# Delta-rule attention and a quantized linear layer on eight cores: other slots for the recurrence's steps, earlier key taps, another moment for the residual load

### What is the reference?

```python
xn = layernorm(x)
q, k, v = (silu(causal_conv1d(xn @ W, w, b, taps=4)) for each of q, k, v)   # 16 heads of 32
q = l2norm(q) / sqrt(32);  k = l2norm(k)
gate = xn @ Wg;  beta = sigmoid(xn @ Wb)
for t in range(T):                       # per head, state S is 32 x 32
    err = (v[t] - k[t] @ S) * beta[t]
    S = S + outer(k[t], err)
    o[t] = q[t] @ S
o = o * rsqrt(mean(o * o) + 1e-5) * nw * silu(gate)
x = x + layernorm(o @ Wo)
xd, wd = fp6_grid(layernorm(x)), fp6_grid(weight)   # blocks of 32, each with a scale
x = x + layernorm(xd @ wd.T + bias)
```

### What does the change do?

The step of the recurrence becomes an item of its own in the plan ("@"). Slots 6 to 9, those of the grams, hold no step; four slots of the y and f products hold two steps, each followed by a quarter of a product in place of a half, and the slots that had no item now have one. ScalarE follows the same assignment. ScalarE also makes the first tap of the key's first half in slot 0 (it was slot 1), and that of the second half at the end of slot 0 (it was slot 2), ahead of the first copy of u; both squares of o come in slot 0. The residual rows of group g are loaded once the inverse of group g+2 has begun, in place of once group g's output is gated. GpSimd scales the first half of y ahead of the key norms.

```diff
-        plan = ("k1.0 k1.1 q0.0", "q0.1", "beta",
-                "", "q1.0 q1.1", "v0.0",
+        plan = ("@ k1.0 k1.1 q0.0", "@ q0.1", "@ beta",
+                "@ q1.0", "@ q1.1", "@ v0.0",
                 "gram0 v0.1", "gram1 v1.0", "gram2 v1.1",
-                "gram3 g0.0", "y0.0", "y0.1",
-                "y1.0", "", "y1.1 d0 d1 g0.1",
-                "f0.0", "f0.1", "f1.0",
-                "x0 x1", "f1.1", "g1.0",
-                "g1.1 k0.0", "k0.1", "")
+                "gram3 g0.0", "@ y0.a @ y0.b", "@ y0.c y0.d",
+                "@ y1.a @ y1.b", "@ y1.c", "@ y1.d d0 d1 g0.1",
+                "@ f0.a @ f0.b", "@ f0.c f0.d", "@ f1.a @ f1.b",
+                "@ x0 x1", "@ f1.c f1.d", "@ g1.0",
+                "@ g1.1 k0.0", "@ k0.1", "@")
...
+        def steps_in(body, slot):
+            counts = [items.split().count(STEP) for items in plan_of(body)]
+            return range(sum(counts[:slot]), sum(counts[:slot + 1]))
...
-                        sp.wait_ge(gated.sem, gated.after(g, NT))
+                        sp.wait_ge(inv_begun.sem, inv_begun.after(g + 2, 1))
...
+                for slot in range(3 * NC):
+                    steps = iter(steps_in(i, slot))
+                    for item in plan_of(i)[slot].split():
+                        if item == STEP:
+                            k = next(steps)
+                            if "back" in stages:
+                                (read_state, solve, update)[k % 3](g1, k // 3)
+                        elif runs(item.split(".")[0], i):
+                            products = part_of(item, i)
+                            if products:
+                                weave(products)
...
-                    for item, at in enumerate((1, 2, 3, 5, 7, 9)):
+                    for item, at in enumerate((0, -1, 3, 5, 7, 9)):
                         if n == at:
                             first_tap(g0, item)
...
-                    if n in (0, 1):
-                        square_o(g2, n)
+                    if n == 0:
+                        for h in range(NT):
+                            square_o(g2, h)
...
+                for slot in range(3 * NC):
+                    for k in steps_in(i, slot):
                         if rec:
-                            step(g1, c)
-                        if rec and n == 2:
-                            move_o(g1, c)
...
+                            (move_z, move_u, move_state)[k % 3](g1, k // 3)
+                        if rec and k % 3 == 2:
+                            move_o(g1, k // 3)
...
+                    if front and slot == 0:
+                        first_tap(g0, 1)
...
+                if tail:
+                    scale_y(g2, 0)
+                if front:
                     key_norms(g0)
                 if tail:
-                    for n in halves:
-                        scale_y(g2, n)
+                    scale_y(g2, 1)
```

More of the change, by code:

```diff
@@ L295, in taps_of @@
             return conv_w if group == 0 else taps[:]
-        plan = ("k1.0 k1.1 q0.0", "q0.1", "beta",
-                "", "q1.0 q1.1", "v0.0",
+        STEP = "@"
+        plan = ("@ k1.0 k1.1 q0.0", "@ q0.1", "@ beta",
[1 row of a table added]
                 "gram0 v0.1", "gram1 v1.0", "gram2 v1.1",
-                "gram3 g0.0", "y0.0", "y0.1",
-                "y1.0", "", "y1.1 d0 d1 g0.1",
-                "f0.0", "f0.1", "f1.0",
-                "x0 x1", "f1.1", "g1.0",
-                "g1.1 k0.0", "k0.1", "")
[5 rows of a table added]
         last_plan = ("", "", "", "", "", "y0.a",
@@ L313, in in_order @@
         def in_order(slots):
-            return list(dict.fromkeys(item.split(".")[0] for items in slots for item in items.replace("+", " ").split()))
+            return list(dict.fromkeys(item.split(".")[0] for items in slots for item in items.split() if item != STEP))
         def plan_of(body):
-            return plan if body < groups else last_plan if body == groups else ("",) * (3 * NC)
+            return plan if body < groups else tuple(f"{STEP} {items}" for items in last_plan) if body == groups else ("",) * (3 * NC)
+        def steps_in(body, slot):
+            counts = [items.split().count(STEP) for items in plan_of(body)]
+            return range(sum(counts[:slot]), sum(counts[:slot + 1]))
         bank_no = {name: b for b, names in enumerate(("g1 beta gram1 gram3 y1 Y1", "x1 k1 gram0 g0 D1 E1", "x0 k0 v0 y0 Y0 E0", "d0 D0 f0 F0 H0 q0 v1", "d1 f1 F1 H1 q1 gram2"))
@@ L433, in pieces_to @@
             return 1 + max(n for n, piece in enumerate(w_pieces) if piece[0] == name)
-        TURN_MAX_AT = (1, 2)
-        SPREAD_AT = (2, 1)
+        TURN_MAX_AT = 5
+        SPREAD_AT = 7
         SCALED_FIRST = 2
@@ L719, in body @@
                     pe.wait_ge(lo_made, len(w_pieces))
-                for c in range(NC):
-                    for n, step in enumerate((read_state, solve, update)):
-                        if "back" in stages:
-                            step(g1, c)
[L724 to L736, removed]
+                for slot in range(3 * NC):
+                    if i == 0:
+                        for name in rests_at.get(slot, ""):
+                            rest_of(name)
+                    if i == 0 and slot == TURN_MAX_AT:
+                        turn_max()
+                    if i == 0 and slot == SPREAD_AT:
+                        spread_max()
+                    steps = iter(steps_in(i, slot))
[8 more added lines that the diff above has]
+                                weave(products)
             for n in range(NT):
@@ L984, in last_part @@
                 def last_part(n):
-                    if n in (4, 5):
-                        norm_x1(g3, n - 4)
+                    if n == 4:
+                        norm_x1(g3, 0)
                     if n in (17, 20):
                         square_f(g3, (17, 20).index(n))
-                for c in range(NC):
-                    for n, step in enumerate((move_z, move_u, move_state)):
+                for slot in range(3 * NC):
+                    for k in steps_in(i, slot):
                         if rec:
-                            step(g1, c)
-                        if rec and n == 2:
-                            move_o(g1, c)
[L996 to L1012, removed]
@@ new lines, in body @@
+                            (move_z, move_u, move_state)[k % 3](g1, k // 3)
+                        if rec and k % 3 == 2:
+                            move_o(g1, k // 3)
+                    if end and slot == 5:
+                        norm_x1(g3, 1)
+                    if front:
+                        front_part(slot)
+                    if tail:
+                        tail_part(slot)
+                    if front and slot == 0:
+                        first_tap(g0, 1)
+                    if (end or weight_half) and slot in (7, 8):
+                        divide_rows(g3, slot - 7)
@@ L1014, in _ @@
+                    if (end or weight_half) and slot == 14:
+                        move_d(g3, 0)
+                        move_d(g3, 1)
+                    if (i, slot) == (1, 20):
+                        sum_outputs()
+                    if (i, slot) == (2, 20):
+                        sum_wf()
+                    if (i, slot) == (3, 3):
+                        centre_wf()
+                    if end:
+                        last_part(slot)
             for i in range(groups):
```

### What does the profiler show before the change?

One profiled execution on the slowest core, in us unless ns is written; L12 is line 12 of the kernel. 1 busy time (PEld: TensorE's weight loads), 2 busy tenths in 40 slices (PEclk: granted clock), 3 DMA queues, 4 the chain that ended last, 5 costly groups with the idle time before them and its releaser, 6 DMA issues.

```text
span 623.1 us, 32619 instructions; the slowest of 8 cores (618.3 to 623.1 us)
## 1 busy us (share of the span) xinstructions
PE 544.4 (87%) x14354; PEld 377.7 (61%) x14354; DVE 508.8 (82%) x1247; ACT 320.7 (51%) x922; POOL 285.8 (46%) x411
## 2 busy tenths in 40 slices
PE   1998999778798988999899989998899989879995
PEld 0883677556656764577656765587557765544431
DVE  1399789998998889887989899879989799965552
ACT  2858538544745484436743484337643673323331
POOL 4016021719872457436472456345662644274241
PEclk9998999989997998999999998999999999979997
DMA  5800100200011001100110001110100010011001
GB/s 173 271 3 1 35 2 6 72 3 4 3 38 37 5 5 36 37 24 18 38 37 20 21 7 35 37 37 5 37 3 21 21 38 4 20 55 37 20 36 50
DMA packets 10323, 21.04 MB, mean 34 GB/s; under 512 B 963, under 2 KB 963, under 8 KB 10182
## 3 DMA queue, kind: packets, MB, share of 16 engines
q1 hardware_dynamic: 10182, 18.95, 9.4%
HBM read 14.75 MB, written 4.19 MB: 30 GB/s over the span
## 4 chain that ended last, share of the span: by engine, by line
PE 53%; DVE 19%; issue 12%; ACT 9%; POOL 4%; DMA 1%; POOLq 0%; SPq 0%; ACTq 0%; DVEq 0%
PE bank L664 6%; PE o_ps L615 6%; PE bank L548 6%; DVE acc L1132 6%; PE bank L549 5%; PE bank L550 5%; PE bank L684 5%; PE bank L539 5%; PE bank L605 4%; DVE outer L1219 4%; DVE inv L1223 4%; ACT grid_q L931 3%; PE state_ps L615 2%; PE chain_ps L615 2%; ACT acc L819 2%
## 5 line engine op out<-in xcount | busy, mean ns | idle before, releaser
L1132 DVE SCALAR_TENSOR_TENSOR acc<-bank,taps,acc 128x253 f32<-128x253 f32 (+2 forms) x252 | 104.0, 469 | 0.0
L1223 DVE TENSOR_TENSOR inv<-inv,outer 128x30 f32<-128x30 f32 (+14 forms) x240 | 86.8, 362 | 8.0
L1219 DVE TENSOR_TENSOR outer<-inv 128x30 f32<-128x30 f32 (+14 forms) x240 | 87.3, 364 | 6.8
L854 ACT ACTIVATE u_sb<-o_ps 128x128 f32<-128x128 f32 x64 | 17.9, 280 | 104.4 <-PE o_ps L615 104.3
L664 PE MATMUL bank<-w_o,o_gated 128*128 128x512 f32 x128 | 67.1, 642 | 1.5 <-issue 1.4
L684 PE MATMUL bank<-w_f,late_rows 128*128 128x512 f32 x128 | 64.8, 631 | 0.0
L1574 POOL TENSOR_TENSOR o_rstd<-o_var,minus_half 128x16 f32<-128x16 f32 x16 | 46.5, 2918 | 20.2 <-DVE o_var L1245 20.2
L1560 POOL TENSOR_TENSOR neg_b_gram<-neg_b_gram,mask_rows 128x256 f32<-128x256 f32 x32 | 22.7, 727 | 59.9 <-DVE neg_b_gram L1180 59.9
L1546 POOL TENSOR_TENSOR kv_tok<-v_tok,k_norm 128x1024 f32<-128x1024 f32 x8 | 15.3, 1912 | 73.5 <-issue 73.5
L931 ACT ACTIVATE grid_q<-z_q,inv_scale 128x32 fp8e4<-128x32 f32 x224 | 48.9, 311 | 0.0
L605 PE MATMUL bank<-kq 32*32 32x64 f32 x2048 | 37.6, 217 | 11.8 <-issue 11.1
(11 more groups left out here) (248 smaller groups left out, 1496.7 us busy)
## 6 DMA issues: line engine op xcount, KB each, us to landing
x_in<-in_x_dram SPq DMA_DIRECT2D x8, 512.0 KB, 3.7
late_rows<-in_x_dram SPq DMA_DIRECT2D x7, 512.0 KB, 4.0
out_dram<-late_rows SPq DMA_DIRECT2D x12, 256.0 KB, 2.2
late_rows<-in_L_attn_Wk_dram SPq DMA_DIRECT2D x4, 256.0 KB, 5.8
late_rows<-in_L_attn_Wq_dram SPq DMA_DIRECT2D x4, 256.0 KB, 8.2
late_rows<-in_L_attn_Wv_dram SPq DMA_DIRECT2D x4, 256.0 KB, 8.7
late_rows<-in_L_attn_Wg_dram SPq DMA_DIRECT2D x4, 256.0 KB, 9.4
z_q<-in_L_ffn_weight_dram SPq DMA_DIRECT2D x2, 512.0 KB, 6.9
```

The source lines that it names most:

```text
L1132: dve.scalar_tensor_tensor(a[:, m, lag:], b[:, m, 0:G - lag], taps_of(g)[:, t, 2 * half + m, j:j + 1], a[:, m, lag:], ALU.mult, ALU.add).t ...
L1219: dve.tensor_tensor(o, inv[:, j + 1:, j:j + 1].broadcast_to([P, n, j]), inv[:, j:j + 1, 0:j].broadcast_to([P, n, j]), ALU.mult).then_inc(s ...
L1223: dve.tensor_tensor(inv[:, j + 1:, 0:j], inv[:, j + 1:, 0:j], o, ALU.add).then_inc(s.sem, 1)
```

### What were the times without the change?

| | |
|---|---|
| time, median of 3 runs | 625.89 us (624.2 to 625.9) |
| the profiled execution's own time | 624.95 us |
| its span on the slowest core (core 2) | 623.1 us (all cores 618.3 to 623.1) |
| busy: TensorE / VectorE / ScalarE / GpSimd | 544.4 / 508.8 / 320.7 / 285.8 us |
| granted TensorE clock, mean by core | 0.967 to 0.978 |
| one body in the steady part (216.9 to 283.7 us) | 66.8 us |
| in it, busy: TensorE / VectorE / ScalarE / GpSimd | 60.05 / 57.62 / 34.87 / 34.21 us |

### Did it help?

New time over old: 0.9958, so close to no change.

The changed kernel takes 623.29 us (median of 20 runs, 619.97 to 633.88) beside 626.55 us for the kernel before on the same chips: a ratio of 0.9958, 95% interval 0.9944 to 0.9972. It is 2.6 us faster by this ratio, where 17.5 were forecast, and it lies above the stated range. All ratios leave out the runs in which some cores ran longer at a lower clock, so they can differ a little from the ratio of the medians, which are over all runs.

A forecast was written before the change was run, and what follows sets the result against it. The prediction took TensorE to pace the kernel, busy 60.05 of 66.8 us a turn. Its terms, 1.7 + 1.2 - 0.4 = 2.5 us a turn, gave 17.5 us over seven turns: 608 us, range 597 to 621.

The forecast's parts named there:

- the plan's terms: Per turn: 1.2 us won by having no steps in the gram slots, 0.4 us lost to new waits behind quarter products.
- a faster result would come: Whole kernel: 608 us predicted, with a chance of 0.84 of being faster by over 0.3%.
- the sum: Per turn: 1.7 + 1.2 - 0.4 = 2.5 us gained, over seven turns 17.5 us.
- TensorE paces the kernel, and that what can be won lies in the gram part: Loop turn of 66.8 us: TensorE works 60.05; about 4 us a turn can be won in the gram part.
- The load's term: Gram part: TensorE's stop read as instructions late behind the 512 KB residual transfer; moving it gains about 1.7 us a turn.
- ScalarE's term: Gram slots: steps wait behind ScalarE's rounding of rows; without steps there, about 1.2 us a turn is gained.
- without the early taps the quicker gram slots would only end in a wait for VectorE: Before y: VectorE must have emptied the v bank; the early key tap removes most of its 3.41 us wait.
- The loss term: Nine steps with only a quarter product behind them: some new waits, about 0.4 us a turn lost.
- every turn gains alike: Loop turns: the same 2.5 us gain counted in each of seven turns, 17.5 us in all.

### Why was the prediction wrong?

The main cause: of the change's three parts the largest, the new plan, which takes the recurrence's steps out of the slots of the grams, was worth nothing in the steady turns and a loss in one early turn. Beside the other two parts it shortened the stretch from the first gram to the first output product y from 15.1 to 11.9 us a turn and lengthened the rest of the turn from 51.3 to 54.6 (means over the cores): the gram stretch could be emptied only as far as VectorE allowed, and the steps came back in full, with a surcharge, among the y and f products, where TensorE had next to no idle time. With the plan alone the kernel took 634.55 us beside 625.22 before (ratio 1.0142). With the residual load moved and the key taps early but the old plan kept it took 0.9883 of the time before, and with all three parts, the change as made, 0.9958. So the plan cost some 4.7 us beside the other two parts, which together had won about 7. The forecast gave the plan's terms, 1.2 won and 0.4 lost a turn, a gain of 5.6 us over seven turns, and the moved load 11.9 us; the load alone won 2.9.

- **That a faster result would come: right in sign, and in part by luck.** 623.29 us beside 626.55, ratio 0.9958; forecast were 17.5 us. ScalarE's new order with the early taps won 3.3 us by itself, and the sum had no term of its own for it.
- **That TensorE paces the kernel, and that what can be won lies in the gram part, about 4 us a turn: half right.** Its idle time was 4.6 us in a steady turn (67.2 - 62.6) and did fall, to 3.1. But its busy time rose from 62.6 to 63.4 us. The sum left this term out.
- **The load's term, 1.7 us a turn for a stop put down to the residual transfer: the step that failed first.** With the load moved alone the kernel gained 2.9 us in all (ratio 0.9954), the stops without a releaser fell only from 2.6 to 2.2 us a turn, and the one of 1.7 to 2.0 us stood at the same matmul with the transfer issued 5.7 us behind it. With the plan alone, the transfer left where it was, they fell to 0.3. So there was as much to be won as was forecast, but the plan won it and not the load. Two things close in time on one core were read as cause and effect. What these stops are, the runs don't show.
- **ScalarE's term, 1.2 us a turn from steps no longer behind the rounding of rows: wrong in the end.** In the gram slots these waits did go. But in the changed kernel TensorE waits for ScalarE's copy of kq ahead of the first gram, 1.2 us a turn in place of 0.6 before, so all its waits for ScalarE fell from 1.9 to 1.4 us a turn. The early taps with the old plan had already brought them to 1.2 or 1.3, and with the plan alone they rose to 2.3: the plan's own share is nothing.
- **That without the early taps the quicker gram slots would only end in a wait for VectorE: right, and too weak.** With the plan alone just this happened: a gram stretch of 14.1 us in place of 15.3, with 2.3 us of waits for VectorE a turn. But the early taps didn't free VectorE either. Its wait of 3.4 us for the first tap became one of 1.5 us for beta's tanh and one of 1.7 us for x, so TensorE still waited for it, 0.8 us a turn.
- **The loss term, 0.4 us a turn for short waits on ScalarE behind the quarters: the wrong loss, and too small.** What grew were the products themselves, and the waits named above. A quarter and the change to the next step take 1.05 us, a half 1.92, so each of five more splits costs 0.18 us, an estimate of 0.9 us a turn; the busy time measured rose by 0.8 or 0.9.
- **That every turn gains alike: wrong.** From body 3 to body 7 (the program's bodies counted from 0) the change as made needed 66.5 us a turn, before it 67.2, and with the old plan beside the other two parts 66.3. From body 2 to body 3 it needed 68.2 us, before it 65.0, with the old plan 64.4. So nearly all that the plan cost beside the other parts lies in this one turn. There seven of the eight cores waited 1.5 to 3.1 us for VectorE ahead of a gram, and none did with the old plan. On two of them the clock fell as well. The timeline of TensorE after the change on one of these, and both kernels' stretches 168.5 to 175 us, before and after:

```profile
163.09 1.09 PE L611 MATMUL bank<-kq 32*32 32x64 f32 x64
...
168.50 1.93 PE L611 MATMUL bank<-kq 32*32 32x64 f32 x64 [2.89 <-DVE p_t L1195]
```

```profile
168.50:175.00 6.50, 5.73 (x240) 4.79 (x229) 6.34 (x17) 5.62 (x23) 4.99 (x7) 1.00 0.27 87
```

```profile
168.50:175.00 6.50, 6.50 (x142) 4.77 (x142) 6.36 (x15) 3.20 (x10) 5.10 (x7) 0.52 0.01 4
```

A gram took 1.93 us and not 1.09, and in the 6.5 us behind the wait the granted clock was 0.52, nearly all at the level of 1.2 GHz, where before it had been 1.00 (2.4 GHz).

The best of the kernels tried had only two of the four steps out of the gram slots and two splits fewer: ratio 0.9842, 64.9 us a turn. It keeps what the plan won (0.8 us of stops a turn, as with all steps moved) and pays less for it (62.8 us busy, 0.2 us of waits for VectorE). Whether the fewer moved steps or the fewer splits did more of that was not told apart.

### What carries over to other kernels?

Work taken out of a stretch where an engine waits is a gain only if the other engines can follow, and if the place where it lands has idle time; price both stretches, and find out who holds the freed one before moving all of it. Here moving half (0.9842) was clearly better than moving all (0.9958), and probably better than moving none (0.9883). A stop that the profile puts down to nothing is no evidence against the transfer that happens to be under way: see first whether it comes with that transfer in every turn, and whether it stands at the same instruction on every core, or move the transfer alone. And a stop called "issue" can still be a wait: look at what the instruction reads and when that was finished.

### What did the runs show of the hardware that was not expected?

- A quarter of a 128x512 f32 product between two steps of 32 x 32 tiles takes 1.05 us and a half 1.92: a change of shape and back costs 0.18 us, though the matmuls are the same.
- The stops without a releaser are tied to the program's place. One of 1.7 to 2.0 us stood at the same matmul on all eight cores with the 512 KB transfer ahead of it and 5.7 us behind it. All 67 of over 0.5 us in four late turns of the kernel before stood at 13 matmuls, in a gram stretch 126 or 127 apart; how long one is differs from core to core (at one of the 13, from 0.9 to 2.4 us). In the changed kernel 17 were left.
- Taking steps out of a stretch gathered TensorE's small waits into a long one. In body 1, where no y products run, the first step behind the grams waited 2.8 us after the change, on all eight cores (on core 3 ScalarE copied rhs only at 110.17 us, behind all roundings, a tap and a square). From 112 to 120 us the granted clock was then 0.50 to 0.65 on the eight cores, where it had been 0.79 to 1.00 before. On core 3:

```profile
110.54 0.65 PE L621 MATMUL o_ps<-rhs,inv_t 32*32 32x32 f32 x32 [2.78 <-issue]
...
112.00:120.00 8.00, 6.69 (x282) 4.67 (x273) 7.59 (x22) 2.91 (x10) 4.87 (x15) 0.50 0.21 71
```

- Neither the fall of the clock nor its price followed from the wait alone. In body 2 the changed kernel's waits of 2.6 to 2.9 us on cores 0, 1, 6 and 7 left the clock at 1.00 from 170 to 176 us. And body 1 took 61.8 us with the low clock (159.9 - 98.1), where it had taken 63.7 before.
